# A different step order for a pipelined attention stage: value and output projection first, the q/k projection in two halves around the scores, the key prefix last

### What does this kernel compute?

```python
x = x + attn(layernorm(x))
x = x + ffn(layernorm(x))

# attn: 16 heads of 16, causal linear attention
q, k, v = x @ Wq.T, x @ Wk.T, x @ Wv.T        # split into heads
q, k = phi(rope(q)), phi(rope(k))             # phi = elu + 1
num_t = q_t @ sum_{s<=t} k_s v_s^T
den_t = max(q_t . sum_{s<=t} k_s, 1e-6)
y = (num / den) @ Wo.T

# ffn: 8 experts, top 2 of each token, hidden 512
xn = rms_norm(x, norm_scale)
ids, weights = top_k(xn @ w_router.T, 2), softmax of the two scores
u, gate = split(xn @ w_up[ids].T)
out = sum over the two of weights * ((u * silu(gate)) @ w_down[ids].T) + x
```

### What was edited?

On each engine the operations of one step of the attention stage are put into another order. TensorE begins with the value projection of tile n+1 and the output projection of tile n-1. The q/k projection of tile n+2, two matmuls into one PSUM bank, is cut in two: the first stands before the scores, the second behind them. The key prefix and the transposes of k for tile n+1 move to the end of the step, behind the attention of tile n. VectorE's four operations on the denominators, and GpSimd's two that go with them, were those of tile n+1 late in step n; they are now those of tile n at the start of step n. The exponentials, the second norm, the loads and squares of the expert weights, the rotation, the router's weights and the splits of the weights move within the lists of their engines. No operation is added or left out, and no shape is changed.

```diff
--- before.py
+++ after.py
@@ -620,40 +620,30 @@
             def step(n):
                 if alive(n - 1):
                     evacuate_y(n - 1)
-                if alive(n - 2):
-                    second_norm(n - 2)
+                if alive(n + 1):
+                    exponents(n + 1)
                 if 0 <= n < experts:
-                    if n == 0:
-                        load_up(0)
-                        load_down(0)
-                    else:
-                        up_squares(n - 1)
-                    if n < experts - 1:
-                        load_up(n + 1)
-                        load_down(n + 1)
-                for p in up_pieces_of(n)[0:1]:
-                    split_high(p)
-                for p in down_pieces_of(n)[0:1]:
-                    split_down_high(p)
+                    load_up(n)
+                    load_down(n)
                 if group_ended(n - 2) is not None:
                     gap_exp(group_ended(n - 2))
                 if alive(n + 1):
                     evacuate_v(n + 1)
                 if alive(n):
                     evacuate_q(n)
-                if alive(n + 2):
-                    exponents(n + 2)
+                if alive(n - 2):
+                    second_norm(n - 2)
+                for p in up_pieces_of(n)[0:1]:
+                    split_high(p)
                 if alive(n):
                     for g in (1, 2, 3):
                         cut(n, g)
-                if 0 < n < experts:
-                    down_squares(n - 1)
-                if n == experts:
+                if 0 < n <= experts:
                     up_squares(n - 1)
                     down_squares(n - 1)
                 for p in up_pieces_of(n)[1:2]:
                     split_high(p)
-                for p in down_pieces_of(n)[1:2]:
+                for p in down_pieces_of(n):
                     split_down_high(p)
                 if alive(n + 1):
                     evacuate_kT(n + 1)
@@ -987,64 +977,57 @@
 
             def step(n):
                 ended, ended2 = group_ended(n - 1), group_ended(n - 2)
+                if alive(n):
+                    key_products(n)
+                    key_sums(n)
+                    floor_sums(n)
+                    denominators(n)
+                if n == experts + 2:
+                    bound_norms()
+                if n == experts + 3:
+                    take_scales()
                 if alive(n - 2):
                     shifts(n - 2)
-                if alive(n + 1):
-                    features(n + 1)
                 if ended2 is not None:
                     rank_products(ended2)
                     gaps(ended2)
                     rank_sums(ended2)
-                if n == experts + 1:
-                    sums_of_squares()
-                for p in up_pieces_of(n)[0:1]:
-                    split_low(p)
-                for p in down_pieces_of(n)[0:1]:
-                    split_down_low(p)
+                if alive(n + 1):
+                    features(n + 1)
                 if ended2 is not None:
                     places(ended2)
-                if n == experts + 2:
-                    bound_norms()
-                if n == experts + 3:
-                    take_scales()
-                if alive(n + 2):
-                    rotate(n + 2)
                 if n == -1:
                     fold_router()
-                if ended2 is not None:
-                    weights_of(ended2)
                 if alive(n + 3) and n > -3:
                     moments_first(n + 3)
                 if alive(n - 1):
                     residual(n - 1)
-                if alive(n):
-                    mask(n, 0)
-                if alive(n - 1):
                     top_values(n - 1)
                     stats_second(n - 1)
                     top_experts(n - 1)
                     moments_second(n - 1)
                 if n > -3 and n < tiles + 1:
                     variances(n)
-                if alive(n + 1):
-                    key_products(n + 1)
+                if ended2 is not None:
+                    weights_of(ended2)
+                if n == experts + 1:
+                    sums_of_squares()
+                for p in up_pieces_of(n)[0:1]:
+                    split_low(p)
+                if alive(n):
+                    mask(n, 0)
+                if alive(n + 2):
+                    rotate(n + 2)
                 if ended is not None:
                     one_hots(ended)
-                if alive(n + 1):
-                    key_sums(n + 1)
-                if ended is not None:
                     member_rows(ended)
-                if alive(n + 1):
-                    floor_sums(n + 1)
+                if alive(n):
+                    state_part(n)
                 if ended is not None:
                     member_sums(ended)
-                if alive(n + 1):
-                    denominators(n + 1)
-                if alive(n):
-                    state_part(n)
                 for p in up_pieces_of(n)[1:2]:
                     split_low(p)
-                for p in down_pieces_of(n)[1:2]:
+                for p in down_pieces_of(n):
                     split_down_low(p)
 
             over_tiles(step)
@@ -1237,25 +1220,25 @@
                 ended2 = group_ended(n - 2)
                 if n == 0:
                     pool.wait_ge(misc_in, 16 * 4)
+                if alive(n):
+                    scale_q(n)
+                if alive(n - 1):
+                    state_sum(n - 1)
                 if n == experts + 2:
                     pool.wait_ge(norms_ready, 2)
                     nc.gpsimd.tensor_tensor(inv_norms[:, :], norms2[:, :], minus_half.to_broadcast([P, 2]),
                                             ALU.pow).then_inc(inv_norms_ready, 1)
-                if alive(n - 1):
-                    state_sum(n - 1)
+                if alive(n):
+                    key_sum(n)
+                if ended2 is not None:
+                    token_columns(ended2)
                 if n < tiles:
                     for m in scatters_of(n):
                         scatter(m)
+                if n < tiles + 1:
+                    roots(n)
                 if alive(n + 2):
                     rotated(n + 2)
-                if ended2 is not None:
-                    token_columns(ended2)
-                if alive(n + 1):
-                    key_sum(n + 1)
-                if n < tiles + 1:
-                    roots(n)
-                if alive(n + 1):
-                    scale_q(n + 1)
                 if group_ended(n - 1) is not None and n < tiles:
                     member_total(group_ended(n - 1))
                 if n >= tiles:
@@ -1320,7 +1303,11 @@
                 pe.wait_ge(xT_loaded[u], 16 * (n // RING + 1))
                 if n >= 1:
                     pe.wait_ge(rot_parts_ready, 3 * n)
-                product(ps_qk[:, :], lambda c: xT[:, u, c, :], lambda c: wqk_sb[:, c, :], KC).then_inc(qk_psum, 1)
+                nc.tensor.matmul(ps_qk[:, :], xT[:, u, 0, :], wqk_sb[:, 0, :], start=True, stop=False)
+
+            def project_qk_rest(n):
+                u = n % RING
+                nc.tensor.matmul(ps_qk[:, :], xT[:, u, 1, :], wqk_sb[:, 1, :], start=False, stop=True).then_inc(qk_psum, 1)
 
             def project_v(n):
                 u = n % RING
@@ -1457,25 +1444,27 @@
                                  stop=True).then_inc(norms_psum, 1)
 
             def step(n):
-                if alive(n + 2):
-                    project_qk(n + 2)
                 if alive(n + 1):
                     project_v(n + 1)
                 if n == -1:
                     fold_router()
+                if alive(n - 1):
+                    output_projection(n - 1)
                 if alive(n):
                     transpose_q(n)
                     masks(n)
-                if alive(n - 1):
-                    output_projection(n - 1)
+                if alive(n + 2):
+                    project_qk(n + 2)
                 if alive(n):
                     scores(n)
+                if alive(n + 2):
+                    project_qk_rest(n + 2)
+                if alive(n):
+                    state_product(n)
+                    attend(n)
                 if alive(n + 1):
                     key_prefix(n + 1)
                     transpose_k(n + 1)
-                if alive(n):
-                    state_product(n)
-                    attend(n)
                 if group_ended(n - 1) is not None:
                     ranks(group_ended(n - 1))
                 if n == experts + 1:
```

### Where does the old version spend its time?

The page is one execution under the profiler, slowest core; times in us unless marked ns, Lnnn a source line. Parts: engine busy times, 40 slices in busy tenths (PEclk is TensorE's granted clock), DMA queues, the critical chain, the costliest instruction groups (busy, mean ns, idle before and its releaser), DMA issues.

```text
span 725.8 us, 17044 instructions
## 1 busy us (share of the span) xinstructions
PE 640.6 (88%) x4724; PEld 418.6 (58%) x4725; DVE 487.5 (67%) x1419; ACT 372.8 (51%) x779; POOL 332.1 (46%) x327
## 2 busy tenths in 40 slices
PE   4999999988899898987049999999999999999992
PEld 1666666666666565665026666666666566666661
DVE  3677888888888889885736555655556565555551
ACT  0589986676767666786543333333333333333330
POOL 1544576666667666673612333332333233332332
PEclk8899999999999999997569999999999999999997
DMA  6556622212222122110323333333333333323331
GB/s 209 210 197 218 234 74 75 74 38 74 75 75 66 46 74 67 46 38 31 132 66 53 60 59 48 56 58 58 58 47 55 58 58 58 53 49 58 60 38 22
DMA packets 43272, 56.71 MB, mean 78 GB/s; under 512 B 5936, under 2 KB 38576, under 8 KB 42192
## 3 DMA queue, kind: packets, MB, share of 16 engines
q0 software_dynamic: 13344, 17.97, 13.7%
q1 hardware_dynamic: 25328, 23.51, 11.8%
q10 hardware_dynamic: 4544, 14.53, 5.5%
HBM read 32.64 MB, written 23.35 MB: 77 GB/s over the span
## 4 chain that ended last, share of the span: by engine, by line
PE 25%; DMA 25%; issue 16%; POOL 10%; ACT 5%; DVE 4%; POOLq 1%; ACTq 0%; DVEq 0%; SPq 0%
DMA out<-attn,token_of 24%; PE bank L1513 10%; POOL routed_rows L1227 6%; PE bank L1540 5%; PE bank L1291 3%; POOL rot L1163 3%; ACT attn L611 2%; PE bank L1424 2%; PE bank L1405 1%; ACT rot L605 1%; PE bank L1418 1%; PE bank L1369 1%; DVE rows L897 1%; PE bank L1392 1%; ACT up_sb L534 1%
## 5 line engine op out<-in xcount | busy, mean ns | idle before, releaser
L1279 POOL DMA_INDIRECT out<-attn,token_of x71 | 110.5, 1557 | 242.5 <-DMA out<-attn,token_of 203.7
L1513 PE MATMUL bank<-up_sb,q_work 128*128 x852 | 196.8, 381 | 0.0
L1513 PEld LDWEIGHTS bank<-up_sb,q_work 128*128 128x128 f16 x852 | 83.7, 98 | 85.6 <-issue 1.7
L672 ACT ACTIVATE q_work<-bank 128x256 f16<-128x256 f32 x71 | 27.2, 383 | 165.7 <-PE bank L1291 165.7
L1540 PE MATMUL bank<-down_sb,q_work 128*128 x568 | 97.1, 273 | 1.5 <-DVE q_work L1109 1.5
L1104 DVE SCALAR_TENSOR_TENSOR attn<-bank,hid_scale,q_work 128x512 f32<-128x512 f32 x71 | 53.3, 751 | 65.1 <-PE bank L1513 65.1
L1227 POOL DMA_INDIRECT routed_rows<-rows,slot_of x64 | 71.5, 1117 | 15.7 <-issue 15.4
L1540 PE MATMUL bank<-down_small,q_work 128*128 x284 | 77.4, 273 | 0.0
L681 ACT ACTIVATE q_work<-bank,unscale 128x512 f32<-128x512 f32 x71 | 48.8, 687 | 49.8 <-PE bank L1513 49.8
L1130 DVE TENSOR_SCALAR attn<-bank,w_row,y_unscale 128x256 f32<-128x256 f32 x71 | 38.6, 544 | 46.5 <-PE bank L1540 46.5
L1540 PEld LDWEIGHTS bank<-down_sb,q_work 128*128 128x128 f16 x568 | 55.5, 98 | 23.4 <-issue 1.7
(11 more groups left out here) (156 smaller groups left out, 1224.7 us busy)
## 6 DMA issues: line engine op xcount, KB each, us to landing
rot_parts<-routed_rows SPq DMA_DIRECT2D x71, 130.0 KB, 2.1
up_sb<-w_up ACTq DMA_DIRECT2D x8, 1024.0 KB, 5.0
xin<-x SPq DMA_DIRECT2D x32, 128.0 KB, 2.2
xT<-x_t SPq DMA_DIRECT2D x32, 128.0 KB, 3.4
down_sb<-w_down ACTq DMA_DIRECT2D x8, 512.0 KB, 6.0
out<-acc SPq DMA_DIRECT2D x32, 128.0 KB, 2.4
out<-attn,token_of POOLq DMA_INDIRECT x71, 3.9
routed_rows<-rows,slot_of POOLq DMA_INDIRECT x64, 3.1
```

The costliest lines, as they stand in the source:

```text
L1279: pool.indirect_dma_start(out=out[:, :], out_offset=bass.IndirectOffsetOnAxis(ap=token_of[:, u, :], axis=0), in_=y[:, u, :], in_offset=Non ...
L1513: last = nc.tensor.matmul(dst[b][:, :], rows_T[:, b, c, :], w[:, part * PIECE:(part + 1) * PIECE], start=k == 0, stop=k == len(products) - 1)
```

### How long did it take before?

| | us or share |
|---|---|
| median of 3 executions | 725.47 (724.08 to 726.98) |
| time of the profiled execution | 727.65 |
| its span in the profile | 725.8 |
| TensorE (PE) busy | 640.6 us, 88% |
| VectorE (DVE) busy | 487.5 us, 67% |
| ScalarE (ACT) busy | 372.8 us, 51% |
| GpSimd (POOL) busy | 332.1 us, 46% |

### Did it help?

New time over old: 1.0243, so slower.

The changed kernel takes 744.87 us (742.41 to 745.09), against 726.23 us for the kernel before in the same session: a ratio of 1.0243, with a 95% interval of 1.0219 to 1.0268. It is slower by 18.6 us.

What follows compares the result with a forecast made beforehand. TensorE was taken to set the attention stage's pace, VectorE close behind (89 and 86 us busy in 100). 28 less 13 less 8 gave about 7 us gained: 718 us; no range, but about 732 us as the counter-case.

Steps and rivals of the forecast that it cites:

- 1.8 us seven times, 13 us: Attention stage: TensorE's value projection, now opening the step, stalls for VectorE's rank products about 1.8 us in seven steps, 13 us.
- The gain: Attention stage: TensorE's waits before key prefix and state product go, 0.95 us a step, some 28 us over 30 steps.
- just enough: Attention step: path from key products to scaled q, about 2.1 us, covered by about 2.3 us of TensorE work, no slack.
- VectorE's late mask: Mask of group 0 behind router's weights and one weight split: attention waits in steps with splits and groups, 8 us.
- The counter-case: Attention stage: VectorE, 86% busy, becomes the loop's limit; split steps take 10.4 instead of 10.06 us, time about 732 us.

### Why was the prediction wrong?

The forecast was 718 us, 7 us faster than before; the kernel takes 744.87 us, 18.6 us slower.

**The main cause.** TensorE now begins a step with the value projection. In one step of four, the one behind a group of tiles whose ranking has to be finished, this projection must not start before VectorE's rank products of the group, and VectorE does those only behind its four operations on the denominators. In seven such steps TensorE waits 1.77 to 3.10 us, 16.6 us in all, and in six of the seven the granted clock then falls: after the wait of 2.43 us it was 0.54 for 3.7 us, and the value and output projections took 1.97 and 1.94 us instead of 1.06 and 1.13. The seven steps lost 22.9 us. With the rank products alone moved ahead of the denominators the kernel took 731.6 us, 13.3 us less. With the kernel before changed only so that the value projection precedes the q/k projection it took 738.3 us against 724.6 us.

**The wait was foreseen, its size nearly, its consequence not.** The prediction counted 1.8 us seven times, 13 us. The waits summed to 16.6 us. What it left out, and so put at nothing, is the clock behind them. With two thrown-away matmuls in the wait, and the value projection as late as before, the kernel took 736.19 us: 8.7 us of the loss were the lower clock.

**The gain was mis-sized, and this is the larger error.** The prediction took the 0.95 us a step that TensorE stood idle before the key prefix and the state product, read from the steps that also split expert weights, and multiplied it by 30 steps: 28 us. In the trace before, the two waits come to 22.0 us over the whole stage, since from tile 0 to tile 7, where no weights are split, they come to 0.2 us only. So 28 us could not be won. And what was there was hardly won: both waits all but vanished (1.4 us are left, in the last two steps), but the 24 steps that rank nothing became only 4.0 us shorter in all, and of those 2.0 lie in the distance from tile 7 to tile 8 and 2.5 in the last two, where the kernel before had run at a lower clock for a while. In the twelve steps from tile 13 to tile 27 that rank nothing the two waits had been 1.06 us a step. In their place TensorE waits 0.59 us a step for the scaled q, and its own busy time is 9.38 instead of 9.13 us, for a reason that the runs do not show; the step takes 10.15 instead of 10.21 us. A removed wait is worth its length only until the next chain ends last.

The wait for the scaled q is the step that the prediction saw as "just enough": a path of 2.1 us from the key products to the scaled q, behind 2.3 us of work on TensorE, with no price put on it. In such a step of the changed kernel the path took 2.6 us (256.38 to 259.00), since GpSimd's scaling took 1.17 instead of 0.62 us. And the key products began 0.7 us behind the work that was to cover them, because a weight split took 1.77 instead of 0.75 us beside GpSimd's sum. TensorE waited 0.98 us. Taking the split out of that collision gave back 3.4 us in the steps that rank nothing, so it is one link and not all.

**VectorE's late mask, put at 8 us, cost almost nothing in the changed kernel.** There TensorE waits 0.83 us in the whole stage for it, none of it in a ranking step. It shows only with the rank products moved: 0.83 us in each of four ranking steps, 5.2 us in the stage. Putting the mask ahead as well shortened the ranking steps by 3.2 us and lengthened the others by 6.4 us, and the kernel took 736.26 us. VectorE then stood idle 1.69 us for the scores with a weight split waiting behind the mask.

**The counter-case did not come as named.** The prediction's strongest way to the other side was a loop through VectorE that makes a step with weight splits 10.4 us long, and 732 us in all. The steps with splits that rank nothing took 10.15 us, with VectorE busy 8.67 us of it. VectorE comes close to a limit only in the ranking steps: with the rank products moved it is busy 11.28 of 11.65 us in those that also split weights.

**What stays open.** With the rank products moved the kernel is still 6.4 us slower than before. Its ranking steps are 10.3 us longer than those of before, with waits of 0.4 to 1.7 us for the rank products and, in five of the seven, of 0.83 or 1.20 us for the mask. An order that takes both away without pushing the key products or the member rows back was not tried. What decides whether the clock falls behind a wait is open too.

### What carries over to other kernels?

When an operation is moved to the head of an engine's list, list every semaphore that it waits for, the rare ones above all, and ask what the operations that stood ahead of it used to cover: here 1.8 us of q/k projection had hidden a wait that comes up in one step of four. A wait of TensorE has a second price if the clock falls behind it, so read the granted clock there as well, and count with both outcomes: here waits of the same length were followed by either. An idle time that was read in one stretch should be summed over the whole stage before it is multiplied by a number of steps: 22.0 us here, not 28. And this sum is an upper bound on the gain; the gain itself is the distance to the next chain that ends last, and on engines that depend on each other in a ring that chain is often close.

### What was not expected of the hardware?

The clock fell after short pauses in an engine that was about 90% busy. In the changed kernel, after waits of 2.06 to 3.10 us the next value projection took 1.81 to 2.10 us instead of 1.06, in six cases of six; after 1.77 us it took 1.13 us. It would be wrong to read a limit between 1.77 and 2.06 us out of this. With VectorE's second weight split moved forward, four of five waits of 1.77 us were followed by projections of 1.88 to 2.10 us, and one wait of 2.06 us by one of 1.13 us. And the same step shows both outcomes behind a wait of 1.70 us: the first line is from the kernel with the rank products moved, the second from the one with the mask moved too.

```profile
318.86 1.13 PE L1280 MATMUL bank<-wv_sb,xT 128*128 128x264 f32 x4 [1.70 <-DVE rank_prod L897]
322.08 2.07 PE L1280 MATMUL bank<-wv_sb,xT 128*128 128x264 f32 x4 [1.70 <-DVE rank_prod L897]
```

The length of the wait alone does not decide; what does is not shown by these runs. Work that is thrown away, 1.96 us in a wait of 2.43 us, kept the clock at 1.00 and made the kernel 8.7 us faster.
